# Where the last 32 matrix sub-batches are built in the first message pass of a graph network

**Profiler page.** How to read it: one execution, slowest core, us unless ns; L and a number is a source line. 1 busy time by engine, 2 the same in 40 slices (tenths; PEclk the granted TensorE clock), 3 DMA queues, 4 the chain that set the end, 5 groups by cost and what they waited for, 6 DMA issues and landing times.

```text
span 8110.5 us, 137608 instructions
## 1 busy us (share of the span) xinstructions
PE 5719.3 (71%) x42680; PEld 4250.9 (52%) x42681; DVE 4728.7 (58%) x10441; ACT 1528.0 (19%) x4319; POOL 4829.1 (60%) x5107
## 2 busy tenths in 40 slices
PE   3676766667656667676664877777767777777777
PEld 2666666666535566665663322222245555555555
DVE  5787888888757888888885000000045555555555
ACT  2111111111131111111110000000033333333333
POOL 1777777777627777777775111111047777777776
PEclk6656566655676665566565999999966666666666
DMA  6444444444444444444443999999922222222222
GB/s 194 81 80 83 82 80 84 81 81 83 75 160 83 84 80 82 83 81 81 83 82 104 409 426 408 426 404 426 427 70 82 82 81 83 82 81 82 82 83 68
DMA packets 795032, 1177.45 MB, mean 145 GB/s; under 512 B 617420, under 2 KB 645485, under 8 KB 766911
## 3 DMA queue, kind: packets, MB, share of 16 engines
q1 hardware_dynamic: 624379, 931.36, 34.9%
q0 software_dynamic: 164496, 230.86, 13.2%
q10 hardware_dynamic: 5684, 9.22, 0.4%
HBM read 919.30 MB, written 258.34 MB: 145 GB/s over the span
## 4 chain that ended last, share of the span: by engine, by line
POOL 42%; issue 20%; DMA 18%; PE 13%; DVE 5%; DVEq 1%; ACT 1%; POOLq 0%; ACTq 0%; SPq 0%
POOL arena L525 26%; POOL arena L557 16%; DMA arena<-B_d 13%; PE ps L1002 4%; PE ps L949 4%; DMA arena<-tab,idx 4%; PE ps L931 1%; DVE ps L1334 1%; DVE arena L1337 1%; PE ps L899 1%; DMA tab<-arena 1%; DVE pair L1298 1%; DVE arena L1335 1%; DMA emb_d<-pair 1%; PE ps L1029 0%
## 5 line engine op out<-in xcount | busy, mean ns | idle before, releaser
L525 POOL DMA_INDIRECT arena<-tab,idx x3232 | 3049.7, 944 | 1176.2 <-issue 1137.3
L949 PE MATMUL ps<-arena 128*128 x6656 | 1344.5, 387 | 912.1 <-DMA arena<-tab,idx 843.8
L557 POOL DMA_INDIRECT arena<-tab,idx x1664 | 1590.1, 956 | 646.5 <-issue 639.5
L949 PEld LDWEIGHTS ps<-arena 128*128 128x128 f32 x6656 | 1281.1, 296 | 989.4 <-issue 987.7
L931 PE MATMUL ps<-arena 128*64 128x98 f32 x15872 | 1340.2, 346 | 432.5 <-DVE arena L1337 422.9
L931 PEld LDWEIGHTS ps<-arena 128*64 128x64 f32 x15872 | 1137.8, 204 | 580.5 <-DVE arena L1337 521.4
L1002 PE MATMUL ps<-arena,ev 128*64 128x512 f32 (+1 forms) x4836 | 1104.0, 603 | 362.1 <-DMA arena<-B_d 274.4
L1335 DVE TENSOR_TENSOR arena<-arena,ps 128x784 f32<-128x784 f32 x992 | 956.9, 965 | 0.0
L1002 PEld LDWEIGHTS ps<-arena,ev 128*64 128x64 f32 x4836 | 392.0, 143 | 1073.8 <-issue 735.8
L1334 DVE TENSOR_TENSOR ps<-arena,ps 128x512 f32<-128x512 f32 x992 | 683.1, 689 | 424.1 <-PE ps L931 423.8
L548 POOL DMA_INDIRECT ev<-emb_d,dvI x186 | 175.3, 943 | 1267.5 <-PE ps L1002 1029.9
(11 more groups left out here) (241 smaller groups left out, 4102.0 us busy)
## 6 DMA issues: line engine op xcount, KB each, us to landing
arena<-B_d SPq DMA_DIRECT2D x186, 3136.0 KB, 24.8
B_d<-arena SPq DMA_DIRECT2D x248, 784.0 KB
arena<-tab,idx POOLq DMA_INDIRECT x4896
arena<-rel_d SPq DMA_DIRECT2D x208, 256.0 KB, 3.3
tab<-arena SPq DMA_DIRECT2D x26, 1024.0 KB, 3.9
arena<-rec_d SPq DMA_DIRECT2D x63, 257.5 KB
attr_s<-arena SPq DMA_DIRECT2D x13, 512.0 KB, 3.1
arena<-attr_s SPq DMA_DIRECT2D x208, 32.0 KB
```

Of the source, the lines that this page charges most:

```text
L525: pool.indirect_dma_start(ring[:, at:at + D], None, table, bass.IndirectOffsetOnAxis(ap=idx[:, k % R, u:u + 1], axis=0)).then_inc(gather_o ...
L557: pool.indirect_dma_start(gat[:, r, k * 2 * D:(k + 1) * 2 * D], None, tab3, bass.IndirectOffsetOnAxis(ap=idx[:, r, k:k + 1], axis=0)).then ...
L949: ins = pe.matmul(ps[6 + r % 2][:, k * D:(k + 1) * D], S[:, r % 2, k, :], ring[:, bass.ds(at[k], D)], start=True, stop=True)
```

**Old kernel.**

| what | value |
|---|---|
| time, median of 3 runs | 8118.68 us (8115.96 to 8122.46) |
| span of the profiled execution | 8110.5 us |
| TensorE busy | 5719.3 us (71%) |
| vector engine busy | 4728.7 us (58%) |
| GpSimd busy | 4829.1 us (60%) |
| ScalarE busy | 1528.0 us (19%) |
| chain that ended last: GpSimd / issue / DMA / TensorE / vector | 42% / 20% / 18% / 13% / 5% |
| tail of the first pass, 192 to 207, on the vector engine | 2110.66 to 2252.53 us |

**Computes.**

```python
h = relu(layernorm(x)); x = x + L0(h, edge_index, ...)   # msg = h[src] @ W_msg, segment_sum by dst, L2 norm
h = relu(layernorm(x)); x = x + L1(h, weight, src, dst, etypes)   # one of 16 weights by edge type, segment_sum
h = relu(layernorm(x)); x = x + L2(h, edge_weight, edge_index, 3)
h = relu(layernorm(x)); x = x + L3(h, edge_index, edge_attr_8, ...)   # edge MLP, segment_sum

def _spmm(edge_vals, edge_index, x):            # L2 does this three times
    dst, src = (edge_index[0], edge_index[1])
    msgs = edge_vals[:, None] * x[src]
    return jax.ops.segment_sum(msgs, dst, num_segments=x.shape[0])
```

**Patch.** The 32 sub-batches of the tail are spread otherwise: four in each of turns 192 to 199 and none in turns 200 to 207, where before each of the sixteen turns had two. Their number, order and content are unchanged, and so is every other turn.

```diff
-    TAIL_TURN = 2
-    BUILT0 = BODIES * PER_BODY + TAIL * R * TAIL_TURN // SUBS
+    TAIL_TURN = (4, 4, 0, 0)
+    BUILT0 = BODIES * PER_BODY + sum(TAIL_TURN) * R // SUBS
...
             for k in range(TAIL):
-                row = TAIL_TURN if n == 0 else 0
-                body(BODIES * BODY + k, [[place(BODIES * PER_BODY, (k * R + r) * row + t) for t in range(row)] for r in range(R)])
+                row, at = (TAIL_TURN[k] if n == 0 else 0), R * sum(TAIL_TURN[:k])
+                body(BODIES * BODY + k, [[place(BODIES * PER_BODY, at + r * row + t) for t in range(row)] for r in range(R)])
```

More of the change, by code:

```diff
@@ L64, in gnn_kernel @@
     TAIL = ITER - BODIES * BODY
-    TAIL_TURN = 2
-    BUILT0 = BODIES * PER_BODY + TAIL * R * TAIL_TURN // SUBS
+    TAIL_TURN = (4, 4, 0, 0)
+    BUILT0 = BODIES * PER_BODY + sum(TAIL_TURN) * R // SUBS
     FIRST = (0, BUILT0)
     CHUNKS = (BUILT0, NCH - BUILT0)
-    assert BODY * sum(PER_TURN) == PER_BODY * SUBS and PER_BODY % 2 == 0 and TAIL * R * TAIL_TURN % SUBS == 0
+    assert BODY * sum(PER_TURN) == PER_BODY * SUBS and PER_BODY % 2 == 0 and len(TAIL_TURN) == TAIL and sum(TAIL_TURN) * R % SUBS == 0
     assert BUILT0 % 2 == 0 and CHUNKS[1] == BODIES * PER_BODY and BODIES > 2 and TAIL >= 3 and NCH < KP
```

**After the run.** New time over old: 0.9986, so close to no change.

| | before | changed |
|---|---|---|
| median of 21 runs | 8119.19 us (8112.66 to 8130.02) | 8107.56 us (8101.75 to 8129.75, and one run of 8505.61) |
| ratio | 1 | 0.9986, 95% interval 0.998 to 0.9992 |
| span of the profiled execution | 8110.5 us | 8127.5 us |

The change makes the kernel faster by 0.14%, 11.4 us by the ratio; the interval goes from 6.5 to 16 us. One of the changed kernel's 21 runs took 8505.61 us, at a mean granted clock of TensorE of 0.524 where the others have 0.67 to 0.68, and is left out of the ratio.

What follows compares the result with a forecast made beforehand. The vector engine's serial work in the first pass's tail was taken to bound the kernel: 42.3 us falls to 22.0, 20.3 less, minus 2 for stores, a gain of 18 us, giving 8100.5 us, range 8095 to 8109.

Steps and rivals of the forecast that it cites:

- within 0.2%: Whole kernel: time changes by less than 0.2% either way, chance 0.33; faster by more (under 8102.4 us) 0.64, slower 0.03.
- The main cause of the gain: First pass after turn 201's accumulation: 42.3 us falls to the second pass's 22.0, 20.3 us less if turn 201 is as early.
- The path: First pass's tail lies on the path, since layer norm, the second table and the second pass follow in series.
- The step that failed: First eight tail turns: 11.0 us of vector work each, about 88 us, plus some 3 us for the next chunk's records.
- a third sub-batch that waits for the gather: Dense turns: a third sub-batch must wait for TensorE's first one, and so for the gather, 2 us in all.
- The reserve for stores and gathers: First pass's tail: the matrix store, now once a turn, may hold up the last gather by some us; 2 us taken off.
- The way to be slower: Dense turns stretch to 14 us or more, gathers start late: 24 us less the 20 gained, about 8123 us; slower 0.03.

**Why the prediction was right or wrong.**

The measured time, 8107.56 us, lies in the forecast range of 8095 to 8109, but only 1.4 us from its upper end; the likeliest case, 8100.5, was too low. A gain of 18 us was forecast, 11.4 us (0.14%) was measured, and "within 0.2%" came true, to which I had given 0.33 against 0.64 for more.

**The main cause of the gain.** The kernel won 20.4 us behind turn 201 and lost 9.0 us ahead of it; 11.4 us are left. Once the last gather of the pass has landed, every sub-batch still to be done lies on the path. Before, twelve of them lay behind the accumulation of turn 201, which is the last turn with a gather. With them gone, the stretch from that accumulation to the end of the pass went from 42.3 to 21.96 us. The forecast had said 22.0, read from the second pass, whose tail has no sub-batches. That step was right to a tenth of a us.

**The path.** That a shorter tail would shorten the whole kernel by as much was right: over eight kernels that place or order the same work otherwise, the time from the issue of the last gather to the end of the pass moved from 52.4 us to between 30.5 and 90.3 us, and the kernel's time moved with it, to within 4 us each time, less than the uncertainty of those times.

**The step that failed.** The mechanism was right and one term of the sum was far too small: the record work, the small operations that prepare the next chunk's records (on the vector engine L1303 to L1320, on TensorE L916 and L922). The sum had "some 3 us" for it, and for the eight turns with four sub-batches 91 us, with 2 us more for a third sub-batch that waits for the gather: 93 us. These dense turns took 101.2 us. A turn without record work took 11.1 us, as forecast (11.0); the turns that hold its parts took 3.0 us more (two turns), 1.4 us more (one) and 1.1 us more (two). The first turn was 2.6 us over, with record work like that of the 1.4 us, a wait of 0.7 us for TensorE's sub-batches and one of 0.4 us for the load of the records.

The record operations themselves add up to 3.4 us on the vector engine, which is what the forecast had. Their position in two in-order queues costs the rest. With four sub-batches a turn, a small product of TensorE and the vector operation that reads it fall into the same turn, TensorE has the product behind its last sub-batch, and the vector engine waited 2.2 us for it in two turns, 4.4 us. And the register loads of the accumulation, which otherwise run beside a long operation, stood behind the small ones: a gap of 0.7 to 0.9 us in six turns, 4.7 us. Before, the same chain was hidden: in those eight turns the vector engine stood 22 us waiting for products that waited for gathers. In the dense turns that wait is gone.

This was shown by taking it away. With TensorE's small product moved ahead of a turn's sub-batches the dense turns fell from 101.2 and 102.1 us (two traces) to 94.5 us; with the register loads moved ahead of them, to 97.9 us; with both, to 93.6 and 93.8 us, within 1 us of the 93 that the forecast had for them. With both the kernel was 0.9974 of the kernel before, a gain of 21 us with an interval of some 8 us to either side, where 18 us had been forecast.

The Trainium skill, TensorE: Matmul & The Clock Gate, section "Architectural detail: the array is 16× 32×32, not 1× 128×128", says that ScalarE and the vector engine are strictly first in, first out. The traces here agree: a wait of 2.18 us at one small vector operation held up an accumulation whose products had long been there, and moving the product that it waited for to another place in TensorE's queue took the wait away.

**The reserve for stores and gathers.** I took off 2 us since the store, now once a turn, might delay the last gather. In the changed kernel that cost nothing: TensorE waited for no gather there, because the dense turns were already later than the gathers; turn 201's accumulation came 18.8 us after the last gather's issue, and before it came 9.8 us after it. Nor do gathers stretch the dense turns: with these put last, where no gathers are in flight, four such turns took 49.2 us, against 50.0 us with gathers beside them. But the fear had a ground. In three traces a store was issued 0.7 us ahead of the last gather or 4.4 to 4.6 us behind it, and the product that waited for that gather started 7.7 to 8.3 us after its issue; in the five traces where the product waited for it and no store came between 10 us ahead of it and 4 us behind it, it started after 4.7 to 5.6 us. With the dense turns shorter this can come onto the path: with the 32 sub-batches over ten turns instead of eight, TensorE stood 3.39 us waiting for that gather. No run varied the stores alone, so that this is read from traces and not shown by experiment.

**The way to be slower.** The forecast saw a slower kernel if all eight dense turns took 14 us or more and the gathers started late for it. Two of eight turns reached 14.1 us, the mean was 12.65, and the gathers did not start late: from the start of turn 192 to the issue of the last gather 88.1 us passed, and 89.7 before.

**What to carry to other kernels.**

When work is moved out of waits into a dense stretch, price its order, not only its durations: list every hand-over between engines, and see whether producer and consumer still lie in different turns. Where they don't, the producer can be moved ahead of the turn's bulk work, and so can register loads. And ask first whether there is another stretch that still waits. Here the second pass had the same gather-paced tail with no extra work in it. With half the sub-batches moved there, two in each of turns 192 to 199 of both passes, the second pass's tail was no longer (30.9 us from its last gather, 30.8 before), and the kernel gained 22 to 24 us where packing them denser gave 11.

**What the runs showed of the hardware that I had not expected.**

- In the bare turns, those without sub-batches or gathers, TensorE is busy without a break, and yet its granted clock is the lower level throughout, 0.50 (1.2 GHz). The changed kernel, turns 201 to 205 (stretch, us, then busy us and instructions of TensorE's products and weight loads, vector engine, ScalarE, GpSimd; granted clock, DMA share, GB/s):

```profile
2234.42:2251.49 17.07, 17.07 (x82) 17.07 (x82) 12.89 (x47) 0.00 (x0) 0.00 (x0) 0.50 0.04 6
```

  The products set the pace there: 3.41 us a turn. In turn 199 of the same kernel, at a granted clock of 1.00 (2.4 GHz), a turn's products took 1.90 us. The clock had fallen from 1.00 to 0.50 between 2227.5 and 2229 us, and in the 1.50 us ahead of that TensorE was busy for 0.90 us. With the sub-batches spread 4, 3, 4, 3, 4, 3, 4, 3, 2, 2 over ten turns, two of the bare turns took 3.19 us at a clock of 0.98 and 2.68 us at 0.50; TensorE was busy in two thirds of the first and 0.60 of the second. The Trainium skill, TensorE: Matmul & The Clock Gate, section "What's actually happening", has the clock at 2.4 GHz when the engine is busy and at 1.2 GHz when idle. This trace differs: the engine entered the stretch at the lower level, was busy all through by the trace (in which the ends of matmuls are modelled), and did not leave it. Why is open; no run here was made for it.
- Executions of the same kernel differ by 10 us and more in the stretch ahead of the tail (last gather issued between 2199.5 and 2217.7 us). A change of 11 us could be seen in a single trace only from a landmark next to the change.
- What a small operation costs depends on what stands around it. One of 0.16 us (L1312) that had itself waited left 0.90 us of issue gap ahead of the accumulation; the gap was gone when the register loads stood elsewhere. In the kernel before the same operation, straight behind one of 0.69 us and with no wait, left none:

```profile
2147.08 0.69 DVE L1337 TENSOR_TENSOR arena<-ps,arena 128x512 f32<-128x512 f32 x1
2147.68 0.15 DVE L1312 TENSOR_TENSOR dcolAll<-ps,stepV 128x1 f32<-128x1 f32 x1
2147.75 1.44 DVE L1298 TENSOR_TENSOR pair<-pair,ps 128x64 f32 x8
```

- A store of 784 KB beside gathers goes with late landings. Without stores in turns 192 to 199 (the dense turns put last) the product of turn 200 started 2.5 us after the issue of its last gather (2198.53 - 2195.99). In the kernel before, with a store issued 0.3 us ahead of that gather and a load of records 1.3 us behind it, it started 7.7 us after it (2198.08 - 2190.38):

```profile
2190.12 0.37 SPq L448 DMA_DIRECT2D B_d<-arena  x1
2190.38 0.94 POOL L525 DMA_INDIRECT arena<-tab,idx  x1 [0.30 <-issue]
...
2198.08 2.18 PE L949 MATMUL ps<-arena 128*128 x9 [8.73 <-DMA arena<-tab,idx]
```
